# Attention projections in fp32 on unsplit operands in place of five fp32r products of split operands

## What was changed

All attention projections become fp32 matmuls on unsplit operands, two for each output: one over the first 128 features, one over the rest (whose tile still has 128 partitions, the upper 64 of x and o being zero). The splitting of the weights, on ScalarE and VectorE at the start of the stage, goes. ScalarE copies the first 128 features of x and of o from PSUM, VectorE the other 64. The second output projection takes 65 columns of weights, of which 37 are used. The warm-up matmuls are fp32 with half the columns.

```diff
+def product_fp32(pe, out, a, b, a_cols, b_cols, moving_weights):
+    last = None
+    for n, (x, w) in enumerate(zip(a, b)):
+        lhs, rhs = (x[:, a_cols], w[:, b_cols]) if moving_weights else (w[:, b_cols], x[:, a_cols])
+        last = pe.matmul(out, lhs, rhs, start=(n == 0), stop=(n == 1))
+    return last
...
-        wqk, wv, wo = Split(sb, "wqk", NQK), Split(sb, "wv", D), Split(sb, "wo", D)
+        w = (w_in, w_in_r)
...
-        x = (sb("x_hi", [DM, SE], F32R), sb("x_lo", [DM, SE], F32R), sb("x_rest", [2 * DR, SE], F32R))
+        x = (sb("x", [DM, SE]), sb("x_rest", [2 * DR, SE]))
...
-        o = (sb("o_hi", [DM, SE], F32R), sb("o_lo", [DM, SE], F32R), sb("o_rest", [2 * DR, SE], F32R))
+        o = (sb("o", [DM, NT + HALF + 2]), sb("o_rest", [2 * DR, NT + HALF + 2]))
...
-            cuts = ((wqk, 0, NQK), (wv, NQK, NQK + D), (wo, NQK + D, NQK + 2 * D))
-            for w, a, b in cuts:
-                act.activation(w.hi[:], w_in[:, a:b], ACT.Copy).then_inc(s_whi, 1)
-                act.activation(w.rest2[:], w_in_r[:, a:b], ACT.Copy).then_inc(s_whi, 1)
...
-                    act.activation(o[0][:, 0:S], ps_o[:, 0:S], ACT.Copy).then_inc(s_ohi, 1)
-                    act.activation(o[2][0:DR, 0:S], ps_o[0:DR, SE:SE + S], ACT.Copy).then_inc(s_ohi, 1)
+                    act.activation(o[0][:, 0:S], ps_o[:, 0:S], ACT.Copy).then_inc(s_o, 1)
...
-                    act.activation(x[0][:, 0:S], ps_q[:, 0:S], ACT.Copy).then_inc(s_xhi, 1)
-                    act.activation(x[2][0:DR, 0:S], ps_q[0:DR, SE:SE + S], ACT.Copy).then_inc(s_xhi, 1)
+                    act.activation(x[0][:, 0:S], ps_q[:, 0:S], ACT.Copy).then_inc(s_x, 1)
...
-            for w, a, b in cuts:
-                dve.tensor_tensor(w.lo[:], w_in[:, a:b], f(w.hi[:]), ALU.subtract).then_inc(s_wlo, 1)
-                dve.tensor_tensor(w.rest_lo[:], w_in_r[:, a:b], f(w.rest2[:]), ALU.subtract).then_inc(s_wlo, 1)
...
-                    dve.wait_ge(s_ohi, 2 * (i - 1))
-                    dve.tensor_tensor(o[1][:, 0:S], ps_o[:, 0:S], f(o[0][:, 0:S]), ALU.subtract).then_inc(s_olo, 1)
-                    dve.tensor_tensor(o[2][DR:, 0:S], ps_o[0:DR, SE:SE + S], f(o[2][0:DR, 0:S]), ALU.subtract
-                                      ).then_inc(s_olo, 1)
+                    dve.wait_ge(s_o, i - 1)
+                    dve.tensor_copy(o[1][0:DR, 0:S], ps_o[0:DR, SE:SE + S]).then_inc(s_or, 1)
...
-                    dve.tensor_tensor(x[1][:, 0:S], ps_q[:, 0:S], f(x[0][:, 0:S]), ALU.subtract).then_inc(s_xlo, 1)
-                    dve.tensor_tensor(x[2][DR:, 0:S], ps_q[0:DR, SE:SE + S], f(x[2][0:DR, 0:S]), ALU.subtract
-                                      ).then_inc(s_xlo, 1)
+                    dve.wait_ge(s_x, i + 3)
+                    dve.tensor_copy(x[1][0:DR, 0:S], ps_q[0:DR, SE:SE + S]).then_inc(s_xr, 1)
...
-                        last = product(pe, ps_q[:, m * SE:(m + 1) * SE], x, wqk, slice(0, SE),
-                                       slice(m * 128, (m + 1) * 128), False)
+                        last = product_fp32(pe, ps_q[:, m * SE:(m + 1) * SE], x, w, slice(0, SE),
+                                            slice(m * 128, (m + 1) * 128), False)
...
-                    product(pe, ps_q[0:KB, 0:D], x, wv, slice(0, KB), slice(0, D), True)
-                    product(pe, ps_q[0:KB, D:2 * D], x, wv, slice(KB, SE), slice(0, D), True).then_inc(s_vmm, 1)
+                    product_fp32(pe, ps_q[0:KB, 0:D], x, w, slice(0, KB), cols, True)
+                    product_fp32(pe, ps_q[0:KB, D:2 * D], x, w, slice(KB, SE), cols, True).then_inc(s_vmm, 1)
...
-                    product(pe, ps_o[0:NT, 0:D], o, wo, slice(0, NT), slice(0, D), True)
-                    product(pe, ps_o[0:NC, D:2 * D], o, wo, slice(NT, S), slice(0, D), True).then_inc(s_pr, 1)
+                    product_fp32(pe, ps_o[0:NT, 0:D], o, w, slice(0, NT), cols, True)
+                    product_fp32(pe, ps_o[0:HALF + 1, D:2 * D], o, w, slice(NT, NT + HALF + 1), cols, True
+                                 ).then_inc(s_pr, 1)
...
-                    pe.matmul(ps_s[1][:, 0:NQK], wqk.hi[:, 0:128], wqk.hi[:], start=True, stop=True)
+                    pe.matmul(ps_s[1][:, 0:NQK // 2], w_in[:, 0:128], w_in[:, 0:NQK // 2], start=True, stop=True)
```

More of the change, by code:

```diff
@@ L308, in attention @@
         s_experts = sem("experts")
-        s_zero, s_whi, s_wlo, s_prep = (sem(n) for n in ("zero", "whi", "wlo", "prep"))
+        s_zero, s_prep = sem("zero"), sem("prep")
         s_tok, s_res, s_store = sem("tok"), sem("res"), sem("store")
         s_stats, s_mom, s_veps, s_rstd, s_xhat = (sem(n) for n in ("stats", "mom", "veps", "rstd", "xhat"))
-        s_t, s_xhi, s_xlo = sem("t"), sem("xhi"), sem("xlo")
+        s_t, s_x, s_xr = sem("t"), sem("x"), sem("xr")
         s_qk, s_k, s_q, s_vmm, s_v, s_vz = (
@@ L318, in attention @@
             sem(n) for n in ("s", "max", "lift", "shift", "exp", "scale", "norm"))
-        s_m, s_a0, s_a1, s_av, s_ohi, s_olo, s_pr, s_resb, s_h1 = (
-            sem(n) for n in ("m", "a0", "a1", "av", "ohi", "olo", "pr", "resb", "h1"))
+        s_m, s_a0, s_a1, s_av, s_o, s_or, s_pr, s_resb, s_h1 = (
+            sem(n) for n in ("m", "a0", "a1", "av", "o", "or", "pr", "resb", "h1"))
         def has(i):
@@ L405, in _ @@
         def _(pool):
-            zeroed = [x[0], x[1], x[2], kt, kt_r, qg_r, q, q_r, o[0], o[1], o[2], xhat]
+            zeroed = [x[0], x[1], kt, kt_r, qg_r, q, q_r, o[0], o[1], xhat]
             for t in zeroed:
@@ L544, in _ @@
             dve.tensor_scalar(wls_r[:], wl_in_r[:], DH ** -0.5, None, ALU.mult).then_inc(s_prep, 1)
-            dve.wait_ge(s_whi, 6)
-            cuts = ((wqk, 0, NQK), (wv, NQK, NQK + D), (wo, NQK + D, NQK + 2 * D))
-            for w, a, b in cuts:
-                dve.tensor_tensor(w.lo[:], w_in[:, a:b], f(w.hi[:]), ALU.subtract).then_inc(s_wlo, 1)
-                dve.tensor_tensor(w.rest_lo[:], w_in_r[:, a:b], f(w.rest2[:]), ALU.subtract).then_inc(s_wlo, 1)
             dve.wait_ge(s_zero, N_ZERO)
@@ L603, in slot @@
                 if j == 4 and has(i + 2):
-                    dve.wait_ge(s_xhi, 2 * (i + 3))
-                    dve.tensor_tensor(x[1][:, 0:S], ps_q[:, 0:S], f(x[0][:, 0:S]), ALU.subtract).then_inc(s_xlo, 1)
-                    dve.tensor_tensor(x[2][DR:, 0:S], ps_q[0:DR, SE:SE + S], f(x[2][0:DR, 0:S]), ALU.subtract
-                                      ).then_inc(s_xlo, 1)
+                    dve.wait_ge(s_x, i + 3)
+                    dve.tensor_copy(x[1][0:DR, 0:S], ps_q[0:DR, SE:SE + S]).then_inc(s_xr, 1)
                 if j in share and has(i + 1):
@@ L633, in _ @@
         def _(pe):
-            pe.wait_ge(s_wlo, 6)
             pe.wait_ge(s_prep, 3)
@@ L681, in slot @@
                 if j == 5 and has(i + 2):
-                    pe.wait_ge(s_xlo, 2 * (i + 3))
+                    pe.wait_ge(s_xr, i + 3)
                     for m in range(3):
-                        last = product(pe, ps_q[:, m * SE:(m + 1) * SE], x, wqk, slice(0, SE),
-                                       slice(m * 128, (m + 1) * 128), False)
+                        last = product_fp32(pe, ps_q[:, m * SE:(m + 1) * SE], x, w, slice(0, SE),
+                                            slice(m * 128, (m + 1) * 128), False)
                     last.then_inc(s_qk, 1)
@@ L691, in slot @@
                     pe.wait_ge(s_k, 2 * (i + 2))
-                    product(pe, ps_q[0:KB, 0:D], x, wv, slice(0, KB), slice(0, D), True)
-                    product(pe, ps_q[0:KB, D:2 * D], x, wv, slice(KB, SE), slice(0, D), True).then_inc(s_vmm, 1)
+                    cols = slice(NQK, NQK + D)
+                    product_fp32(pe, ps_q[0:KB, 0:D], x, w, slice(0, KB), cols, True)
+                    product_fp32(pe, ps_q[0:KB, D:2 * D], x, w, slice(KB, SE), cols, True).then_inc(s_vmm, 1)
                 if j == 2 and has(i - 2):
-                    pe.wait_ge(s_olo, 2 * (i - 1))
-                    product(pe, ps_o[0:NT, 0:D], o, wo, slice(0, NT), slice(0, D), True)
-                    product(pe, ps_o[0:NC, D:2 * D], o, wo, slice(NT, S), slice(0, D), True).then_inc(s_pr, 1)
+                    pe.wait_ge(s_or, i - 1)
+                    cols = slice(NQK + D, NQK + 2 * D)
+                    product_fp32(pe, ps_o[0:NT, 0:D], o, w, slice(0, NT), cols, True)
+                    product_fp32(pe, ps_o[0:HALF + 1, D:2 * D], o, w, slice(NT, NT + HALF + 1), cols, True
+                                 ).then_inc(s_pr, 1)
                 if j == 4 and has(i - 1):
@@ L723, in _ @@
             steps(pe, step)
-N_ZERO = 17
+N_ZERO = 15
 class ExpertWeights:
```

## The program it belongs to

```python
h = concat([tokens(x), txt], axis=1)
xn = layernorm(h)
q, k, v = split_heads(xn @ Wqkv + bqkv)            # scale on q
attn = einsum('bhqd,bhkd->bhqk', q, k)
attn = softmax(einsum('bhqk,hg->bgqk', attn, Wl) + bl)
attn = einsum('bhqk,hg->bgqk', attn, Ww) + bw
h = h + heads_joined(einsum('bhqk,bhkd->bqhd', attn, v)) @ Wproj + bproj
h = h + experts(layernorm(h))
```

## The kernel as it stood

| | before |
|---|---|
| time, median of 3 (range) | 2563.47 us (2563.23 to 2566.12) |
| profiled execution: its time, its span | 2561.21 us, 2559.4 us |
| granted TensorE clock, mean over the span | 0.986 of full speed |
| TensorE matmul busy, share of the span | 2488.2 us, 97% |
| VectorE busy | 1787.0 us, 70% |
| ScalarE busy | 1123.2 us, 44% |
| GpSimd busy | 794.0 us, 31% |
| 500 to 1000 us (attention): TensorE, VectorE, ScalarE, GpSimd busy | 500.0, 370.4, 265.6, 252.9 us |
| 500 to 1000 us: granted clock | 1.00 |

### One profiled run, no edit

One profiled execution on the slowest core, in us unless ns is written; L12 is line 12 of the kernel. 1 busy time (PEld: TensorE's weight loads), 2 busy tenths in 40 slices (PEclk: granted clock), 3 DMA queues, 4 the chain that ended last, 5 costly groups with the idle time before them and its releaser, 6 DMA issues. The chain is left out here.

```text
span 2559.4 us, 61856 instructions
## 1 busy us (share of the span) xinstructions
PE 2488.2 (97%) x20864; PEld 2355.1 (92%) x20864; DVE 1787.0 (70%) x5534; ACT 1123.2 (44%) x3855; POOL 794.0 (31%) x1760
## 2 busy tenths in 40 slices
PE   8699999999999999999999997899999999999998
PEld 8599999999999999999999997799999999999997
DVE  4577777777777777777777775767676767676763
ACT  3255555555555555555555555333333333333331
POOL 2355445454555455544555453000000000000000
PEclk9799999999999999999999998999999999999998
DMA  5012000000000000000000000101010101011100
GB/s 166 13 40 61 16 18 17 15 16 18 17 14 16 18 18 14 18 16 18 15 16 16 18 17 25 25 21 33 21 32 21 32 21 33 22 31 26 27 21 18
DMA packets 83075, 65.22 MB, mean 25 GB/s; under 512 B 7882, under 2 KB 82586, under 8 KB 82978
## 3 DMA queue, kind: packets, MB, share of 16 engines
q1 hardware_dynamic: 81922, 63.06, 8.9%
q0 software_dynamic: 1056, 1.07, 0.2%
HBM read 46.06 MB, written 18.04 MB: 25 GB/s over the span
## 5 line engine op out<-in xcount | busy, mean ns | idle before, releaser
L489 ACT ACTIVATE at_ex<-at_bank,at_shift 120x165 f32<-120x165 f32 x1088 | 417.6, 392 | 223.2 <-POOL at_shift L423 221.4
L658 PE MATMUL at_bank<-co_kron,at_ex 121*83 121x120 f32 (+1 forms) x4352 | 509.2, 266 | 0.0
L646 PE MATMUL at_bank<-at_kt,at_qg 128*120 128x166 f32 x2176 | 493.6, 308 | 5.0 <-DVE at_qg_r L615 4.9
L647 PE MATMUL at_bank<-at_kt_r,at_qg_r 128*120 128x166 f32 x2176 | 484.8, 304 | 0.0
L658 PEld LDWEIGHTS at_bank<-co_kron,at_ex 121*83 121x83 f32 (+1 forms) x4352 | 476.3, 152 | 0.3 <-issue 0.3
L429 POOL TENSOR_TENSOR at_ex<-at_ex,at_scale 120x495 f32<-120x495 f32 (+1 forms) x384 | 370.8, 966 | 168.7 <-DVE at_scale L564 168.6
L891 ACT ACTIVATE ex_act_g<-ex_bank 128x480 f32<-128x480 f32 x264 | 150.8, 571 | 608.4 <-PE ex_bank L96 608.4
L646 PEld LDWEIGHTS at_bank<-at_kt,at_qg 128*120 128x120 f32 x2176 | 339.4, 183 | 22.3 <-issue 16.6
L1014 DVE TENSOR_TENSOR ex_hid<-ex_act_g,ex_bank 128x480 f32<-128x480 f32 x264 | 171.2, 649 | 262.4 <-ACT ex_act_g L891 262.2
L647 PEld LDWEIGHTS at_bank<-at_kt_r,at_qg_r 128*120 128x120 f32 x2176 | 353.0, 183 | 0.0
L557 DVE TENSOR_REDUCE at_neg_max<-at_bank 120x3 f32<-120x495 f32 (+1 forms) x384 | 240.7, 627 | 139.7 <-PE at_bank L647 139.4
(11 more groups left out here) (199 smaller groups left out, 5305.0 us busy)
## 6 DMA issues: line engine op xcount, KB each, us to landing
ex_h<-h_scratch SPq DMA_DIRECT2D x22, 360.0 KB, 3.8
ex_hres<-h_scratch SPq DMA_DIRECT2D x22, 360.0 KB, 3.8
out<-ex_y SPq DMA_DIRECT2D x88, 90.0 KB, 1.7
em_x<-in_xT SPq DMA_DIRECT2D x32, 216.0 KB, 2.6
at_tok<-in_txt SPq DMA_DIRECT2D x64, 96.0 KB
at_res<-in_txt SPq DMA_DIRECT2D x64, 96.0 KB
h_scratch<-at_hout SPq DMA_DIRECT2D x64, 96.0 KB
at_tok<-h_scratch SPq DMA_DIRECT2D x64, 27.8 KB
```

The costliest lines, as they stand in the source:

```text
L489: last = act.activation(ex[0:HQ, j % EX, k, :], ps_s[b][0:HQ, k * SE:k * SE + S], ACT.Exp, bias=shift[:, b, k:k + 1], accum_out=total[:, b ...
L646: pe.matmul(out, qg[:, pa, t * HQ:(t + 1) * HQ], kt[:, pa, :], start=True, stop=False)
L647: last = pe.matmul(out, qg_r[:, pa, t * HQ:(t + 1) * HQ], kt_r[:, pa, :], start=False, stop=True)
L658: last = pe.matmul(bank_[b][0:keys.stop - keys.start, n * HQ:(n + 1) * HQ], ex[0:HQ + 1, j % EX, n, keys], kron[:], start=True, stop=True)
```

## Forecast, written ahead of the run

TensorE was taken to bound the attention stage; about 1.55 us saved an image, 99 us over 64 images, plus 3 us at the stage's start gave 2563.5 - 102 = 2461 us, between 2445 and 2492.

## On the chip

The edit cost 1.8% of the run time.

The kernel became slower. The median went from 2563.35 us to 2608.51 us; the ratio is 1.0176, 95% interval 1.0157 to 1.0195.

A forecast was written before the change was run, and what follows sets the result against it.

The forecast's parts named there:

- TensorE bounds the attention stage: Attention stage: TensorE waited once, 0.4 us, between 200 and 1500 us, so time taken from its stream shortens each image.
- what goes: Attention projections: 35 matmuls an image removed, priced 0.96 us values, 1.06 output, 1.75 query and key, together 3.77 us.
- what comes: Attention projections: 14 fp32 matmuls an image, six at 0.145 us and eight at 0.165 us, 2.19 us in all.
- The start of the stage: Start of the attention stage: the splitting of the weights goes, an estimated 3 us saved.
- The feared waits: Shorter projection slots: VectorE's load and exponentials due before logits reuse their bank might cost a few tenths of a microsecond an image.
- The other side: Projections: an fp32 matmul holds TensorE about 0.3 us, fourteen take 4.3 us against 3.77, kernel about 2595 us; slower 0.03.

## Review

### Why the prediction was wrong

2461 us were forecast, 102 us less, and 2608.5 us came, 45 us more. The main cause is that each fp32 matmul call is two matmul records in TensorE's stream and was charged as one.

**Right: TensorE bounds the attention stage.** It was busy 500.0 of 500 us before and after, without a wait there, and time taken out of its stream comes off the image (the stage's step for one image, 23.13 us before and 23.88 us after): with half of the fp32 calls left out, those over the last 64 features, the kernel took 2473.9 us in place of 2608.5, and an image lost 2.14 us, which is the length of those calls.

**Read rightly, but 0.22 us too high as a price: what goes.** The 35 fp32r matmuls of an image's projections (fp32r is the form that takes rounded operands; five such calls made one output) were charged with the three stretches from the first start to the start behind the last, 0.96 + 1.06 + 1.75 = 3.77 us. What their removal gives back is about 3.55 us, as the paragraph on the handover shows.

**Wrong, and the step that failed: what comes, 14 fp32 matmuls at 0.145 or 0.165 us, 2.19 us an image.** The distance between the starts of two records was read rightly; how many there would be was not. The rate came from records of fp32 logits matmuls, and the number from calls in the code, taking one call for one record. But an fp32 call is two records. The profile before showed it twice. Line 646 is called once for each of 17 query tiles of 64 images, 1088 times, and its row counts 2176; an fp32r call has one record. And the timeline had 12 records for each group of six mixing calls. The row from the page of the kernel before:

```profile
L646 PE MATMUL at_bank<-at_kt,at_qg 128*120 128x166 f32 x2176 | 493.6, 308 | 5.0 <-DVE at_qg_r L615 4.9
```

So 14 calls are 28 records: 12 of 0.141 us and 16 of 0.163 us, 4.30 us where 2.19 were charged. With 3.77 us for what goes, a saving of 1.58 us an image (put as about 1.55) becomes a loss of 0.53. The main cause of the slowdown is this: two fp32 calls of two records each are longer than five fp32r calls. A projection of 192 moving columns with 83 weight columns took 5 x 0.088 = 0.44 us before and 2 x 0.325 = 0.65 us after.

Two runs showed it from both sides. The kernel before, with two fp32r products for each projection output in place of five, has as many calls as the changed kernel and took 2443.6 us, 165 us less than it: the number of calls isn't what costs. The changed kernel with one fp32 call for each output, 7 calls in 14 records, took 2473.9 us, near the forecast of 2461: fourteen records cost what the prediction charged, 2.14 against 2.19 us.

The Trainium skill, FP8 and Floating Point Precision, section "TensorE Precision Notes", counts four passes for true FP32. By that, at a column a cycle and 2.4 GHz, 166 columns are an estimated 4 x 166 / 2.4 = 277 ns and 192 columns 320 ns. The trace agrees in the time of a call, 0.282 us and 0.325 us at a granted clock of 1.00; it shows a call as two records, not four.

**Missing: the handover from fp32 to fp32r.** 0.75 us an image were lost, not 0.53. The first fp32r call of a group starts early behind fp32 records, and the second starts late behind the first. From TensorE's timeline of the kernel before (start us, length us, engine, line, tiles, count):

```profile
800.25 0.98 PE L658 MATMUL at_bank<-co_kron,at_ex 121*83 121x120 f32 x8
801.00 0.33 PE L96 MATMUL at_bank<-at_wv_hi,at_x_hi 128*83 128x192 f32 x1
801.16 0.25 PE L96 MATMUL at_bank<-at_wv_hi,at_x_lo 128*83 128x192 f32 x1
801.25 0.25 PE L96 MATMUL at_bank<-at_wv_lo,at_x_hi 128*83 128x192 f32 x1
...
815.61 0.45 PE L647 MATMUL at_bank<-at_kt_r,at_qg_r 128*120 128x166 f32 x2
815.78 0.35 PE L96 MATMUL at_bank<-at_x_hi,at_wqk_hi 128*128 128x166 f32 x1
815.97 0.28 PE L96 MATMUL at_bank<-at_x_lo,at_wqk_hi 128*128 128x166 f32 x1
816.08 0.27 PE L96 MATMUL at_bank<-at_x_hi,at_wqk_lo 128*128 128x166 f32 x1
```

The changed kernel at the same two places:

```profile
800.49 0.98 PE L651 MATMUL at_bank<-co_kron,at_ex 121*83 121x120 f32 x8
801.31 0.49 PE L105 MATMUL at_bank<-co_w_in,at_x 128*83 128x192 f32 x2
...
816.55 0.45 PE L640 MATMUL at_bank<-at_kt_r,at_qg_r 128*120 128x166 f32 x2
816.83 0.45 PE L105 MATMUL at_bank<-at_x,co_w_in 128*128 128x166 f32 x2
```

Behind the mixing the first value projection started after 0.75 us in fp32r and 0.82 us in fp32, behind the last logits the first query and key projection after 0.17 and 0.28 us; for the output projection it was 1.16 and 1.23 us. The early start is no gain: the second fp32r call came 0.16 us behind the first at the values and 0.19 us at the queries and keys, where the later ones are 0.09 and 0.11 us apart. The stretches that add up to 3.77 us hold these three long distances but not the early starts. By the distances of the later calls, the 35 calls are 20 x 0.111 + 15 x 0.088 = 3.54 us. 4.30 us take their place, 0.76 us more, and 0.75 were measured. Charging 3.77 us for what goes was about 0.22 us an image too much, 14 us in 64 images, in the same direction as the main error.

**Not equally for all projections.** With the query and key projections alone in fp32 an image took 0.05 us more (2568.3 us in all, against 2562.4 before), with the output projection alone 0.30 us more (2576.0 us); of the 0.75 us, 0.40 are left for the values, which weren't run alone. The timelines agree: from the start of the mixing ahead of the value projections to the logits behind them it was 1.71 us before and 2.12 us after. The cause is what the calls cost in each group. With 128 weight columns fp32r calls started 0.111 us apart, with 166 moving columns and with 192 alike; with 83 or 37 weight columns and 192 moving ones they started 0.088 us apart. So five of the wide ones (0.555 us) nearly equal two fp32 calls of 166 columns (0.564 us), but not two of 192 columns (0.65 us). The Trainium skill, TensorE: Matmul & The Clock Gate, section "LDWEIGHTS (loading the stationary operand)", gives a weight load as its columns / 1.2 in ns, an estimated 107 ns for 128 columns and 69 ns for 83; the distance between starts in the trace, 0.111 us, agrees with the first. With 83 columns the 192 moving ones (an estimated 80 ns at 2.4 GHz, 88 ns measured between starts) would be the longer part. That the longer of the two sets the pace fits these rows, but no run varied it.

**The start of the stage.** 3 us were forecast for the splitting of the weights, which the changed kernel leaves out. VectorE's first operation that comes once an image (the last step of the layernorm's statistics) came 1.9 us earlier (74.84 against 76.69 us), so this had the right sign and was a little high.

**The feared waits.** The prediction allowed a few tenths of a microsecond an image for waits of TensorE once the slots are shorter. None came, as nothing got shorter. They exist: with two fp32r products per output an image became 1.92 us shorter where 2.12 were expected, and the other 0.2 us went into TensorE waiting for GpSimd's normalised tokens, not for VectorE or ScalarE, which the prediction feared.

**The other side.** The prediction's way to a slower kernel, that a call holds the engine for its recorded 0.3 us, gave 2595 us and so was near by luck: the recorded length of one record (0.304 us for 166 columns) happens to be close to two distances between starts (0.282 us), but the engine is held for two records of 0.141 us. It was given a chance of 0.03, and one division of the record count by the calls would have decided it.

### What to carry to other kernels

Before a rate read from a trace is multiplied by calls in the code, divide the row's count by the calls that the code makes: here an fp32 matmul was two records and an fp32r one a single record. Replacing five split fp32r calls by two fp32 calls pays only if the five take longer, and here they never did: 0.44 against 0.65 us for weight tiles of 83 columns, 0.555 against 0.564 us for full ones with 166 moving columns. Price a group of calls from the start ahead of it to the start behind it, as a change of precision moves the first start. If fewer products are precise enough, the split form is the one to thin out: with two of the five fp32r products, 14 calls an image, the kernel ran in 2443.6 us.

### What the hardware did that was not expected

The price of an fp32 call didn't depend on the width of the weight tile: with 192 moving columns it was 0.325 us with 128, 83 and 65 weight columns alike, while an fp32r one went from 0.111 us with 128 to 0.088 us with 83 or 37. The fp32 transposes, in contrast, were one record a call, 0.11 us for 128 moving columns. And the first fp32r matmul behind fp32 ones started 0.07 to 0.11 us earlier than an fp32 one did in its place, while the second came 0.07 to 0.08 us later than the steady distance, so that the early start gained nothing.
